# A gather-bound graph network: every row by GpSimd, node steps two groups apart, target lists behind x

## The chip, the cores and the metric

The kernel runs on one core of a Trainium2 chip. The metric is the device time of one execution in microseconds (us). One execution was also taken by the hardware profiler; its views are what the prediction works from. Engines: PE (TensorE matmul; PEld its weight loads), DVE (VectorE), ACT (ScalarE), POOL (GpSimd), SP (SyncE, which here only issues transfers).

## The reference

A pre-layernorm graph network with three message layers over 12500 nodes of 128 features and 212500 edges (sorted by target, self loops included):

```python
h = relu(layernorm(x))
h = h @ enc_w + enc_b;  h_list = [h]
for l in range(3):
    e = edge_attr @ edge_w[l] + edge_b[l]
    msg = relu(h_list[l][src] + e)
    agg = segment_sum(msg, dst, n_nodes)
    z = (1 + eps[l]) * h_list[l] + agg
    z = relu(z @ mlp_w1[l] + mlp_b1[l]) @ mlp_w2[l] + mlp_b2[l]
    h_list.append(relu(z))
return x + concatenate(h_list, 1) @ out_w + out_b
```

## The kernel before

**Head.** x comes in six parts (line 285, ACT's queue). DVE takes the statistics, POOL and ACT normalise (lines 405, 467), PE turns units of 4 x 128 nodes and multiplies by the encoder (lines 644, 653), DVE and ACT copy the rows out of PSUM (lines 834, 479), and SP stores each unit into the table `h_table` in device memory (line 298). Between these stores SP also loads the target lists `dst_n` and `dst_i`, the source indices `idx` and the lists of single rows `row_at` (lines 302 to 309, after stores 8, 10 and 12), and some parameters. After the loop DVE finds the span of targets of every group (`find_spans`, lines 838 to 842) and later a plan of which node unit may be computed in which half body (`find_units`, lines 844 to 886).

**Layers.** A layer has 1661 tiles of 128 edges, in 416 groups of 4 tiles (the last group has one), in 26 bodies of 16 groups. A slot of the ring `rows` holds a group, and there are 16 slots, so group g waits until group g - 16 has been summed (`agg_done`). For each group:

- POOL gathers h_table[src] for its tiles, one indirect DMA of 128 rows per tile (line 410). The code of POOL is written out, without a loop.
- The fourth tile of groups 13 and 14 of every body is fetched row by row instead. SP issues 48 rows of group 13 and 128 of group 14 (line 347), ACT the other 80 of group 13 (line 595); each is a transfer of 512 bytes whose address comes from a register that was loaded from `row_at`.
- PE makes the edge terms two groups ahead (`e_terms`, line 690) and later the window sums with a one-hot matrix (`sums`, line 694). DVE makes the one-hot matrix (line 937), adds edge terms to rows (line 951) and adds the window sums to `agg_t` (line 947). ACT applies relu (line 605). Each engine goes through the groups in order.
- A node unit (512 nodes) is computed inside a half body of 8 groups once all of its edges are in. Its steps hang behind fixed groups kk of the half: PE `node_z`, `node_h`, `node_out` behind the sums of kk = 1, 2, 3 (lines 713 to 734); ACT `relu_z`, `relu_h` and the store behind kk = 2, 3, 5; DVE `node_take` behind kk = 4 (lines 988 to 994). The last, partial unit of a layer comes after all groups, and its store (line 572) is what the first gather of the next layer waits for (`stored`).
- ACT loads the edge attributes of the next half body (line 583) and, in the last layer, stores the outputs (line 561).

There is also a far pass for groups whose targets span over 64 nodes; with these inputs it does not run.

Of the kernel before, what the change touches and what calls it, by code (L numbers as in the profile page):

```python
# [5 lines left out]
P = 128  # L6
# [15 lines left out]
SYNC_GROUP, SHARED_GROUP = 14, 13  # L22
SHARED_BY_SYNC = 48
CHUNK = 16
ACT_ROWS = 8
# [4 lines left out]
def gnn_kernel(nc, x_t, src_t, src_g, dst_t, dst_g, ea_t, enc_w, enc_b, edge_w, edge_b, w1, b1, w2, b2,  # L30
               eps, out_w, out_b, out, edges, nodes):
    f32, i32, u8 = mybir.dt.float32, mybir.dt.int32, mybir.dt.uint8
# [25 lines left out]
    assert REST == RING and EP % CHUNK == 0 and SHARED_BY_SYNC % CHUNK == 0  # L58
    assert (EP - SHARED_BY_SYNC) % ACT_ROWS == 0 and (EP - SHARED_BY_SYNC) // ACT_ROWS < SHARED_GROUP < SYNC_GROUP < RING - 1

# [3 lines left out]
    h_bytes = [h.rearrange("n d -> (n d)").bitcast(u8) for h in h_table]  # L64
# [3 lines left out]
    with ctx:  # L68
# [6 lines left out]
        def sems(name, n):  # L75
# [8 lines left out]
        far_attr = sb("far_attr", [KA, EP])  # L84
        row_at = sb("row_at", [2, (NFULL + 1) * EP], i32)
# [116 lines left out]
        row_at_in = sem("row_at_in")  # L202
        sync_fetched = sem("sync_fetched")
        shared_fetched = sem("shared_fetched")
# [11 lines left out]
            ("pool", nc.gpsimd), ("act", nc.scalar), ("pe", nc.tensor), ("dve", nc.vector), ("sp", nc.sync))}  # L216
# [71 lines left out]
        def table_row(l, eng, at):  # L288
            byte = eng.snap(at, donate=True, min_val=0, max_val=(NR * P - 1) * (D * 4))
            return h_bytes[l % 2][bass.ds(byte, D * 4)].rearrange("(a d) -> a d", a=1)  # L290

        @block.sync
        def _(sp):
            for i in range(NI):
# [6 lines left out]
                if i == 8:  # L301
                    sp.dma_start(dst_n, dst_g.rearrange("c (g e) -> c g e", g=GR)).then_inc(s_dst, 16)
                if i == 10:
                    sp.dma_start(dst_i, dst_t).then_inc(s_dst_t, 16)
                if i == 12:
                    sp.dma_start(idx[0:EP, :], src_t).then_inc(idx_in, 16)
                    for u, k in enumerate((SYNC_GROUP, SHARED_GROUP)):
                        of_group = src_g.rearrange("(b t) e -> b t e", t=RING * TG)[:, k * TG + TG - 1, :]
                        sp.dma_start(row_at[u:u + 1, :].rearrange("a (b e) -> a b e", e=EP), of_group.unsqueeze(0))\
                          .then_inc(row_at_in, 16)  # L310
                if i == 14:
                    sp.dma_start(encb[:, :], enc_b).then_inc(s_par, 16)
                    sp.dma_start(encb_row, enc_b.rearrange("d a -> a d")).then_inc(s_par, 16)
                    sp.dma_start(b1s[:, :], b1).then_inc(s_par, 16)
                    sp.dma_start(b2s[:, :], b2).then_inc(s_par, 16)
                if i == 18:
                    sp.wait_ge(s_zeroed, 4)
                    sp.dma_start(attr[0][0:KA - 1, :], ea_t[:, 0:HB * EP]).then_inc(attr_in[0], 16)
                if 0 <= i - (NI - TG - 2) < TG:
# [5 lines left out]
                      .then_inc(s_edgew, 16)  # L325
                if i == 16:
# [4 lines left out]
            named = itertools.count()  # L331
            for l in range(L):

                def far_pass():
                    with sp.Fori(0, NG) as g:
                        take(sp, f_next, 1)
                        sp.dma_start(far_idx[0:EP, :], src_t[:, bass.ds(g * TG, TG)]).then_inc(f_idx, 16)
                        sp.dma_start(far_attr[0:KA - 1, :], ea_t[:, bass.ds(g * EP, EP)]).then_inc(f_attr, 16)

                def fetch_rows(b, u, group, count, fetched):  # L340
                    for first in range(0, count, CHUNK):
                        with ExitStack() as held:
                            at = [held.enter_context(sp.register(f"sync_at{next(named)}")) for _ in range(CHUNK)]
                            sp.load(at, row_at[u:u + 1, bass.ds(b * EP + first, CHUNK)])  # L344
                            for i in range(CHUNK):
                                row = rows[first + i:first + i + 1, group, TG - 1, :]
                                sp.dma_start(row.bitcast(u8), table_row(l, sp, at[i])).then_inc(fetched, 16)  # L347

                def fetch_body(b):
                    def freed(group):  # L350
                        before = l * NG + group + 1 + S0 - RING
                        if not isinstance(b, int):
                            wait_apart(sp, agg_done, b * RING + before)
                        elif b or l:
                            sp.wait_ge(agg_done, b * RING + before)

                    freed(SHARED_GROUP)
                    fetch_rows(b, 1, SHARED_GROUP, SHARED_BY_SYNC, shared_fetched)
                    freed(SYNC_GROUP)
                    fetch_rows(b, 0, SYNC_GROUP, EP, sync_fetched)  # L360
# [738 lines left out]
```

## Time and profile before

| | us |
|---|---|
| median of 3 runs | 6132.52 (6131.39 to 6132.53) |
| profiled execution, its own time | 6132.69 |
| its span, first to last instruction | 6130.7 |
| POOL busy, of it | 4594.7 (75%) |
| PE busy, of it | 4774.5 (78%) |
| mean granted TensorE clock | 0.583 of 2.4 GHz |

A row of the page's costliest groups names line, engine and operation, output and input, count, busy time with the mean of one, and then the idle time of the engine just ahead of these instructions, with what ended most of it. "issue" means that the engine waited for nothing that the profile shows. In the timeline each row is a start, a length, engine, line and operation, and in brackets the idle time before it.

### The profile page before, as it was taken

Reading aid. Unit: us, or ns where it says so; the run is one execution under the profiler, and the core shown is the slowest. Engines: PE = TensorE matmul, PEld = TensorE weight load, DVE = VectorE, ACT = ScalarE, POOL = GpSimd, SP = SyncE. Lnnn points to the kernel's source line nnn. Section 1 sums busy time; section 2 is a strip of 40 time slices with the busy share of each in tenths; the row PEclk is TensorE's granted clock in tenths of the full one; section 3 lists DMA queues with packets and bytes.
Section 4 is the critical chain, followed back from the end, with each engine's and each line's share of the span. In section 5 each row is a group of like instructions: output and inputs, shape, how many; then the busy total and the mean of one; then the engine's idle time right before and its main releaser. Section 6 shows DMA issues by size and latency. Waiting matters only on the chain.

```text
span 6130.7 us, 99522 instructions
## 1 busy us (share of the span) xinstructions
PE 4774.5 (78%) x14396; PEld 2973.7 (49%) x14397; DVE 1649.4 (27%) x4169; ACT 991.6 (16%) x1597; POOL 4594.7 (75%) x4920
## 2 busy tenths in 40 slices
PE   7877777777777777777777777777777777777777
PEld 5544444444444444444444444444444444444444
DVE  6222222222222222222222222222222222222222
ACT  5111111111111111111111111111111111111111
POOL 7777777777777677777777777767777777777776
PEclk8555555555555555555555555555555555555555
DMA  4222222222222222222222222222222222222222
GB/s 144 65 65 65 65 65 65 65 65 65 65 64 64 63 64 65 65 64 65 65 65 65 63 65 65 65 63 64 65 65 65 63 65 65 65 65 64 65 65 61
DMA packets 226385, 408.03 MB, mean 67 GB/s; under 512 B 102514, under 2 KB 125302, under 8 KB 225318
## 3 DMA queue, kind: packets, MB, share of 16 engines
q0 software_dynamic: 154464, 316.65, 18.8%
q10 hardware_dynamic: 38176, 70.63, 3.9%
q1 hardware_dynamic: 33293, 16.92, 1.0%
q14 instruction: 436, 3.56, 0.2%
q8 instruction: 16, 0.26, 0.0%
HBM read 378.11 MB, written 25.69 MB: 66 GB/s over the span
## 4 chain that ended last, share of the span: by engine, by line
POOL 32%; PE 17%; issue 16%; SPq 16%; DMA 11%; DVE 3%; ACT 3%; ACTq 1%; DVEq 0%; POOLq 0%
POOL rows L410 32%; SPq L347 13%; PE bank L694 10%; DMA rows<-h_table,idx 10%; PE bank L690 5%; SPq L344 4%; DVE rows L951 3%; ACT rows L605 3%; ACTq L595 1%; PE bank L713 0%; PE bank L668 0%; PE bank L660 0%; PE bank L715 0%; ACTq L592 0%; DMA h_table<-rows 0%
## 5 line engine op out<-in xcount | busy, mean ns | idle before, releaser
L410 POOL DMA_INDIRECT rows<-h_table,idx x4827 | 4557.7, 944 | 1507.4 <-issue 1332.1
L694 PEld LDWEIGHTS bank<-onehot,rows 128*128 128x128 f32 x9966 | 2066.0, 303 | 2720.5 <-ACT rows L605 2598.3
L694 PE MATMUL bank<-onehot,rows 128*128 128x64 f32 x9966 | 2209.5, 397 | 1310.1 <-ACT rows L605 1299.7
L690 PE MATMUL bank<-edgew,attr 65*128 65x512 f32 x2496 | 2215.0, 999 | 8.8 <-DMA w2s<-w 8.8
L951 DVE TENSOR_TENSOR rows<-bank,rows 128x512 f32<-128x512 f32 x1248 | 860.1, 689 | 3452.7 <-DMA rows<-h_table,idx 3085.6
L605 ACT ACTIVATE rows<-rows 128x512 f32<-128x512 f32 x1248 | 783.2, 628 | 5051.6 <-DVE rows L951 4774.9
L690 PEld LDWEIGHTS bank<-edgew,attr 65*128 65x128 f32 x2496 | 658.5, 307 | 267.8 <-issue 267.8
L937 DVE TENSOR_TENSOR onehot<-bank,dst_rel 128x256 f32<-128x256 f32 x1248 | 516.6, 414 | 204.4 <-issue 204.4
L947 DVE TENSOR_TENSOR agg_t<-bank,agg_t 128x64 f32 x1248 | 270.3, 217 | 711.9 <-PE bank L694 711.6
L713 PE MATMUL bank<-agg_t,w1s 128*128 (+1 forms) x150 | 149.1, 1097 | 1.5 <-DVE agg_t L947 1.5
L734 PE MATMUL bank<-outw,h_t 128*128 128x128 f32 x588 | 149.6, 398 | 0.7 <-ACT h_t L556 0.7
L721 PE MATMUL bank<-hid,w2s 128*128 128x512 f32 x300 | 145.4, 608 | 0.0
L734 PEld LDWEIGHTS bank<-outw,h_t 128*128 128x128 f32 x588 | 142.3, 326 | 1.2 <-ACT h_t L556 1.2
L715 PE MATMUL bank<-agg_t,w1s 128*128 (+1 forms) x150 | 125.5, 935 | 0.0
L547 ACT ACTIVATE hid<-bank,b1s 128x512 f32<-128x512 f32 (+1 forms) x150 | 94.5, 667 | 21.2 <-PE bank L713 10.5
L715 PEld LDWEIGHTS bank<-agg_t,w1s 128*128 128x128 f32 x150 | 50.4, 336 | 74.9 <-issue 74.4
L721 PEld LDWEIGHTS bank<-hid,w2s 128*128 128x128 f32 x300 | 52.2, 196 | 37.1 <-issue 34.4
L994 DVE TENSOR_TENSOR out_acc<-bank,out_acc 128x512 f32 (+1 forms) x75 | 50.4, 672 | 17.6 <-PE bank L734 17.6
L556 ACT ACTIVATE h_t<-bank,b2s 128x512 f32<-128x512 f32 (+1 forms) x75 | 49.8, 664 | 22.2 <-PE bank L721 22.1
L988 DVE COPY h_n<-bank 128x512 f32<-128x512 f32 (+1 forms) x50 | 33.6, 673 | 62.5 <-PE bank L731 62.5
L405 POOL TENSOR_SCALAR rows<-out_acc,rstd,nmr 128x128 f32<-128x128 f32 x75 | 32.5, 451 | 15.1 <-DVE nmr L827 15.1
L713 PEld LDWEIGHTS bank<-agg_t,w1s 128*128 128x128 f32 x150 | 40.8, 332 | 2.0 <-issue 2.0
(85 smaller groups left out, 447.2 us busy)
## 6 DMA issues: line engine op xcount, KB each, us to landing
rows<-h_table SPq DMA_DIRECT2D x13728, 0.5 KB
rows<-h_table ACTq DMA_DIRECT2D x6240, 0.5 KB
rows<-h_table,idx POOLq DMA_INDIRECT x4827
attr<-ea_t ACTq DMA_DIRECT2D x155, 256.0 KB
h_table<-h_n ACTq DMA_DIRECT2D x48, 256.0 KB, 2.2
h_table<-rows SPq DMA_DIRECT2D x24, 256.0 KB, 2.6
out<-out_acc ACTq DMA_DIRECT2D x24, 256.0 KB, 2.3
out_acc<-x_t ACTq DMA_DIRECT2D x4, 1280.0 KB, 11.6
```

Source lines behind the costliest of these rows:

```text
L344: sp.load(at, row_at[u:u + 1, bass.ds(b * EP + first, CHUNK)])
L347: sp.dma_start(row.bitcast(u8), table_row(l, sp, at[i])).then_inc(fetched, 16)
L410: return g.indirect_dma_start(dst, None, h_table[l % 2], bass.IndirectOffsetOnAxis(ap=index, axis=0))
L605: nc.scalar.activation(part, part, ACT.Relu).then_inc(relued, 1)
L690: return nc.tensor.matmul(dst[0:EP, 0:tiles * D], cols, edgew[:, l, 0:tiles * D], start=True, stop=True)
L694: last = nc.tensor.matmul(dst[:, 0:WIN], rows[0:EP, slot, j, :], onehot[0:EP, hot_slot, j, :], start=(j == 0), stop=(j == tiles - 1))
L713: nc.tensor.matmul(zh_ps[:, 0:cols], w1s[:, 0:D], moving, start=True, stop=True).then_inc(z_done, 1)
L721: last = nc.tensor.matmul(zh_ps[:, 0:cols], w2s[:, c, :], hid[:, c, 0:cols], start=(c == 0), stop=(c == HC - 1))
L734: last = nc.tensor.matmul(zh_ps[:, j * D:(j + 1) * D], cols[:, j, :], outw[:, l + 1, :], start=True, stop=True)
L937: return v.tensor_tensor(onehot[0:EP, slot, 0:tiles, :], numbers[0:EP, :].unsqueeze(1).broadcast_to([EP, tiles, WIN]), dst_rel[0:EP, bass. ...
L947: return v.tensor_tensor(cols, ps[:, 0:WIN], cols, ALU.add)
L951: return v.tensor_tensor(part, ps[0:EP, 0:tiles * D].rearrange("p (t d) -> p t d", d=D), part, ALU.add)
```

## The change

1. Single-row transfers are gone: POOL gathers all four tiles of groups 13 and 14, too. `row_at`, `src_g`, the rows' semaphores, their waits on DVE and the scaling of `row_at` (line 884) go with them.
2. The steps of a node unit stand two groups apart: PE behind kk = 1, 3, 5, ACT behind 2, 4, 7, DVE behind 6.
3. `dst_n`, `dst_i` and `idx` are loaded on ACT's queue right behind x; the two reductions of `find_spans` run inside DVE's loop of row copies, behind steps 18 and 20.
4. SP loads the edge attributes (both halves of a body, each as its buffer is free) and stores the outputs of the last layer in a loop of its own, behind its loads. The far pass uses `attr[0]`.

```diff
 @block.sync, loop over the units of the table
-                if i == 8:
-                    sp.dma_start(dst_n, dst_g...).then_inc(s_dst, 16)
-                if i == 10:
-                    sp.dma_start(dst_i, dst_t).then_inc(s_dst_t, 16)
-                if i == 12:
-                    sp.dma_start(idx[0:EP, :], src_t).then_inc(idx_in, 16)
-                    ... row_at ...
                 if i == 18:
-                    sp.wait_ge(s_zeroed, 4)
-                    sp.dma_start(attr[0][0:KA - 1, :], ea_t[:, 0:HB * EP]).then_inc(attr_in[0], 16)
+                    sp.wait_ge(s_zeroed, 3)
 @block.sync, layers
-                def fetch_rows(b, u, group, count, fetched): ...
-                fetch_body(0)
-                with sp.Fori(1, NFULL) as b:
-                    fetch_body(b)
-                fetch_body(NFULL)
+                def load_attr(body, half):
+                    sp.dma_start(attr[half][0:KA - 1, :], ea_t[:, bass.ds((body * 2 + half) * (HB * EP), HB * EP)])\
+                      .then_inc(attr_in[half], 16)
+                sp.wait_ge(e_done, l * NG + S0)
+                load_attr(0, 0)
+                load_attr(0, 1)
+                with sp.Fori(1, NFULL) as c:
+                    for half in range(2):
+                        sp.wait_ge(e_done, c * RING + (l * NG + half * HB + S0 - HB))
+                        load_attr(c, half)
+                for half in range(-(-REST // HB)):
+                    sp.wait_ge(e_done, NFULL * RING + l * NG + half * HB + S0 - HB)
+                    load_attr(NFULL, half)
                 far_passes(sp, load_extra(sp), far_pass)
+            with sp.Fori(0, ND) as i:
+                sp.wait_ge(o_added, i + ((L - 1) * NU + 1 + N0))
+                sp.dma_start(out[...], out_acc[...]).then_inc(s_out, 16)
 @block.gpsimd
-                    if slot in (SYNC_GROUP, SHARED_GROUP):
-                        tiles = TG - 1
-                    elif tiles < TG:
+                    if tiles < TG:
 @block.scalar
+            act.dma_start(dst_n, dst_g...).then_inc(s_dst, 16)
+            act.dma_start(dst_i, dst_t).then_inc(s_dst_t, 16)
+            act.dma_start(idx[0:EP, :], src_t).then_inc(idx_in, 16)
             act.wait_ge(s_const, N_CONST)
...
-                        if kk == 1:
-                            load_next_attr(b, half)
-                        if kk in (2, 3, 5) and groups - half * HB >= HB:
+                        if kk in (2, 4, 7)[:3 if l < L - 1 else 2] and groups - half * HB >= HB:
                             with act.If(unit > 0):
-                        if k < (EP - SHARED_BY_SYNC) // ACT_ROWS:
-                            fetch_rows(b, SHARED_BY_SYNC + k * ACT_ROWS)
 @block.tensor
-                        if kk in (1, 2, 3) and groups - half * HB >= HB:
+                        if kk in (1, 3, 5) and groups - half * HB >= HB:
 @block.vector
-                dve.wait_ge(row_at_in, 32)
-                own(v.tensor_scalar(row_at[:, :], row_at[:, :], float(D * 4), None, ALU.mult))
...
+                if i == 18:
+                    find_end(0, ALU.min)
+                elif i == 20:
+                    find_end(1, ALU.max)
...
-                        if k in by_rows:
-                            wait_apart(dve, e_done, first_group + (k + 1 + S0))
-                            take(dve, by_rows[k], 16 * EP)
-                        dve.wait_ge(gathered[k], (b + (l * uses_of_slot(k) + 1)) * (16 * (TG - (k in by_rows))))
+                        dve.wait_ge(gathered[k], (b + (l * uses_of_slot(k) + 1)) * (16 * TG))
-                        if kk == 4 and groups - half * HB >= HB:
+                        if kk == 6 and groups - half * HB >= HB:
```

## Rows read from the trace of the kernel before

**Rows 1.** The page: busy time, and three of its costliest groups.
```profile
PE 4774.5 (78%) x14396; PEld 2973.7 (49%) x14397; DVE 1649.4 (27%) x4169; ACT 991.6 (16%) x1597; POOL 4594.7 (75%) x4920
...
L410 POOL DMA_INDIRECT rows<-h_table,idx x4827 | 4557.7, 944 | 1507.4 <-issue 1332.1
...
L694 PE MATMUL bank<-onehot,rows 128*128 128x64 f32 x9966 | 2209.5, 397 | 1310.1 <-ACT rows L605 1299.7
...
L951 DVE TENSOR_TENSOR rows<-bank,rows 128x512 f32<-128x512 f32 x1248 | 860.1, 689 | 3452.7 <-DMA rows<-h_table,idx 3085.6
```
**Rows 2.** Line 410 in layer 1: shortest, median, longest ns; idle us, times.
```profile
L410 POOL DMA_INDIRECT rows<-h_table,idx x1609: 940/944/961, 2085.6 to 4093.4; - x179
...
  PE bank L694: 69.3, 227
```
**Rows 3.** Timeline of POOL: first and last gather of layers 1 and 2.
```profile
2085.61 0.94 POOL L410 DMA_INDIRECT rows<-h_table,idx  x1 [13.81 <-issue]
...
4093.43 0.94 POOL L410 DMA_INDIRECT rows<-h_table,idx  x1 [0.31 <-issue]
4109.19 0.94 POOL L410 DMA_INDIRECT rows<-h_table,idx  x1 [14.82 <-issue]
...
6117.15 0.94 POOL L410 DMA_INDIRECT rows<-h_table,idx  x1 [0.30 <-issue]
```
**Rows 4.** First gathers (timeline), and the single-row transfers by line.
```profile
59.82 1.14 POOL L410 DMA_INDIRECT rows<-h_table,idx  x1 [6.77 <-DMA h_table<-rows]
61.26 0.94 POOL L410 DMA_INDIRECT rows<-h_table,idx  x1 [0.30 <-issue]
62.51 0.94 POOL L410 DMA_INDIRECT rows<-h_table,idx  x1 [0.30 <-issue]
...
L347 SPq DMA_DIRECT2D rows<-h_table x13728: 224/225/463, 92.3 to 6112.3; - x199
...
L595 ACTq DMA_DIRECT2D rows<-h_table x6240: 217/232/584, 124.9 to 6100.4; - x195
```
**Rows 5.** DVE's adds from 135 to 215 us; busy time from 3000 to 3080.
```profile
L951 DVE TENSOR_TENSOR rows<-bank,rows x22: 678/691/692, 135.5 to 214.6; 128x512 f32<-128x512 f32 x22
...
3000.00:3080.00 80.00, 63.19 (x189) 39.73 (x190) 20.40 (x53) 12.17 (x20) 60.47 (x65) 0.59 0.24 65
```
**Rows 6.** The page's DMA issues: count, size, median us from issue to landing.
```profile
out<-out_acc ACTq DMA_DIRECT2D x24, 256.0 KB, 2.3
```
**Rows 7.** Timeline at the end of layer 0: the last full unit, the drain.
```profile
2062.64 2.02 PE L734 MATMUL bank<-outw,h_t 128*128 128x128 f32 x8
...
2065.61 0.68 DVE L988 COPY h_n<-bank 128x512 f32<-128x512 f32 x1
...
2072.56 0.69 DVE L951 TENSOR_TENSOR rows<-bank,rows 128x512 f32<-128x512 f32 x1 [2.58 <-DMA rows<-h_table,idx]
...
2073.97 2.40 PE L694 MATMUL bank<-onehot,rows 128*128 128x64 f32 x10 [1.76 <-ACT rows L605]
```
**Rows 8.** The head: one piece of the chain, busy time from 50 to 55, timeline.
```profile
31.37 7.32 DMA h_table<-rows
...
50.00:55.00 5.00, 5.00 (x47) 5.00 (x46) 1.38 (x2) 3.72 (x9) 3.05 (x8) 1.00 0.80 280
...
36.06 6.45 POOL L405 TENSOR_SCALAR rows<-out_acc,rstd,nmr 128x128 f32<-128x128 f32 x15 [1.80 <-DVE nmr L827]
...
46.59 6.46 POOL L405 TENSOR_SCALAR rows<-out_acc,rstd,nmr 128x128 f32<-128x128 f32 x15 [4.08 <-DVE nmr L827]
...
58.75 2.29 DVE L839 TENSOR_REDUCE lo<-rows 104x4 f32<-104x2048 int32 x1
```
**Rows 9.** Timeline of DVE and POOL at the longest gather.
```profile
87.07 1.89 DVE L880 TENSOR_TENSOR dst_rel<-rows,onehot 128x1664 f32<-128x1664 int32 x1
87.59 3.41 POOL L410 DMA_INDIRECT rows<-h_table,idx  x1 [0.30 <-issue]
89.00 1.88 DVE L884 TENSOR_SCALAR row_at<-row_at 2x3328 int32<-2x3328 int32 x1
```

More of the change, by code:

```diff
@@ L329, in _ @@
                     sp.dma_start(outb[:, :], out_b.partition_broadcast(P)).then_inc(s_par, 16)
-            named = itertools.count()
             for l in range(L):
@@ L337, in far_pass @@
                         sp.dma_start(far_idx[0:EP, :], src_t[:, bass.ds(g * TG, TG)]).then_inc(f_idx, 16)
[L338 to L360, printed above, removed]
@@ L362, in _ @@
-                if l == 0:
-                    for u in range(4):
-                        sp.wait_ge(p_stored[u], (NI + 3 - u) // 4 * 16)
-                    sp.wait_ge(s_ready, 1)
-                else:
-                    sp.wait_ge(stored, l * NU * 16 + 16)
-                fetch_body(0)
-                with sp.Fori(1, NFULL) as b:
-                    fetch_body(b)
-                fetch_body(NFULL)
+                        sp.dma_start(attr[0][0:KA - 1, 0:EP], ea_t[:, bass.ds(g * EP, EP)]).then_inc(f_attr, 16)
@@ L530, in _ @@
             n_far = load_extra(act)
-            for u in range(4):
-                act.wait_ge(p_stored[u], (NI + 3 - u) // 4 * 16)
-            named = itertools.count()
             def load_weights(l):
@@ L577, in node_body @@
                     relu_h(i)
-                    (store if l < L - 1 else store_out)(i)
-                def load_next_attr(b, half):
-                    if isinstance(b, int) and half == 1:
-                        if l < L - 1:
-                            act.dma_start(attr[0][0:KA - 1, :], ea_t[:, 0:HB * EP]).then_inc(attr_in[0], 16)
-                    else:
-                        act.dma_start(attr[1 - half][0:KA - 1, :],
-                                      ea_t[:, bass.ds((b * 2 + half + 1) * (HB * EP), HB * EP)])\
-                           .then_inc(attr_in[1 - half], 16)
-                def fetch_rows(b, first):
-                    with ExitStack() as held:
-                        at = [held.enter_context(act.register(f"act_at{next(named)}")) for _ in range(ACT_ROWS)]
-                        act.load(at, row_at[1:2, bass.ds(b * EP + first, ACT_ROWS)])
-                        for i in range(ACT_ROWS):
-                            row = rows[first + i:first + i + 1, SHARED_GROUP, TG - 1, :]
-                            act.dma_start(row.bitcast(u8), table_row(l, act, at[i])).then_inc(shared_fetched, 16)
+                    if l < L - 1:
+                        store(i)
                 def edge_body(b, groups):
@@ L605, in edge_body @@
                         nc.scalar.activation(part, part, ACT.Relu).then_inc(relued, 1)
[L606 to L608 removed]
+                        if kk in (2, 4, 7)[:3 if l < L - 1 else 2] and groups - half * HB >= HB:
                             with act.If(unit > 0):
[L610 to L617 removed]
+                                (relu_z if kk == 2 else relu_h if kk == 4 else store)(unit_before(unit))
                 with act.Fori(0, NFULL) as b:
```

65 lines of the change are left out of this document (17 added, 48 removed).

## The prediction

> **What bounds the kernel now.** I read four views in this order. First the page's busy line: PE is busy 78% of the span and POOL 75% [rows 1], so busy shares alone leave two candidates. Second, what ended their idle time. Of PE's idle time ahead of the window sums L694, nearly all ends with ACT's relu, ACT follows DVE's add L951, and of DVE's 3452.7 us idle ahead of that add 3085.6 end when gathered rows land [rows 1]. So PE, ACT and DVE are one chain that is fed too slowly. POOL waits for nobody: of 1507.4 us idle, 1332.1 are "issue" [rows 1], some 0.3 us ahead of each gather, and the 69.3 us that layer 1 puts down to PE are 227 such gaps, 0.3 us each, named after a signal that had come long before [rows 2]. Third, the timeline of POOL [rows 3]: in layer 1 the first gather starts at 2085.61 and the last at 4093.43, and there are 1609 [rows 2], so (4093.43 - 2085.61) / 1608 = 1.2486 us each; layer 2 gives (6117.15 - 4109.19) / 1608 = 1.2487. A layer is one unbroken row of gathers, and a body of 16 groups, with 62 of them, takes 62 x 1.2487 = 77.4 us. Fourth, where POOL doesn't gather: the head up to 59.82 [rows 4], the drains of 13.81 and 14.82 us between layers, and a tail of 6130.7 - 6117.15 = 13.6 us [rows 3].
>
> **The single-row transfers.** They stand for the fourth gather of groups 13 and 14: 13728 on SP and 6240 on ACT [rows 4], 128 to a tile, so 156 tiles, which is 26 bodies x 2 groups x 3 layers. The change gives these tiles back to POOL: 4827 + 156 = 4983 gathers. POOL is the bound and its row has no hole that could take them, so all lie on the path: 156 x 1.2487 = **+194.8 us**. A body becomes 64 x 1.2487 = 79.9 us. What goes away is work beside the path: a row takes some 0.23 us of SP's or ACT's queue [rows 4], and taking it out brings nothing where POOL is last. Does a gather get cheaper without the rows beside it? SP's first one came at 92.3 us, and before that gathers started at 61.26 and 62.51, 1.25 us apart [rows 4], as in layers 1 and 2 with rows all the time. So I take no change; the two layers' means differ by 0.0001 us, which I widen to 0.0005: 2.5 us either way over 4983.
>
> **Can the consumers follow?** A group must pass in 4 x 1.2487 = 4.99 us. At the start of layer 0 they are behind and work without a pause for rows: DVE's adds then come 22 in 80 us [rows 5], 3.6 us a group and 57.6 a body, with no unit in that stretch. A unit, nearly one per body, has four PE steps of which one is 2.02 us [rows 7], by that some 8 us; that leaves 79.9 - 57.6 - 8 = 14 us over in a body. Later PE is busy 63.19 of 80 us [rows 5]. The steps of a node unit two groups apart (PE behind 1, 3, 5, ACT 2, 4, 7, DVE 6) cost nothing within a layer: 16 ring slots, 80 us of gathers, cover the order of the work. If that cover were gone, each unit would show on POOL as a wait over 0.3 us. The attribute loads move from ACT to SP, one per half body as its buffer is free, eight groups (40 us) ahead; SP has nothing else to do then. The output stores of the last layer move to SP, too, behind its last attribute load, 16 groups (80 us) before the end. Such a store takes 2.3 us from issue to landing [rows 6]; 24 one after the other are 55 us and end ahead of the tail. Zero, and at most 2 us if the last of them lands late.
>
> **The drains.** In the last half body of a layer a unit is computed. Before, PE's last step for it (L734, 2.02 us, and the turning ahead of it) was over by 2064.7, nine us ahead of the layer's last sums at 2073.97 [rows 7]. Now it sits directly ahead of the sums of group 14, and DVE's take of the unit (a 0.68 us copy and two more operations) directly ahead of the add of group 15. From the add at 2072.56 to the end of the last sums at 2076.37 pass 3.8 us [rows 7], and group 14 lands 5 us after group 13, so most of the step falls into the 1.2 us that are free there and into the 1.4 us that DVE and ACT need for group 14 next; at PE's lower clock 1 to 2 us stick out. I take +1.0 us for each drain and the tail, bounds 0 and 2.7 (the whole step): **+3.0**, 0 to 8.1. The store behind ACT's step 7 is only one issue, ahead of the last partial unit's.
>
> **The head.** The first gather waits for the last store into the table [rows 4]. Today the 832 KB lists stand on SP's queue between these stores; the chain has one store of 7.32 us there, against the usual 2 to 3, and POOL's last part of x waits 4.08 us for DVE where the part before waited 1.80 [rows 8]: 2.3 us too long. Behind x on ACT's queue the lists move earlier, beside the first few stores, which have four buffers to be late in. Against that stand three more issues on ACT ahead of its first root, and the two reductions of 2.3 us that move between DVE's row copies; DVE was busy only 1.38 of the 5 us from 50 to 55 [rows 8], so about 0.3 us of them overhang. I take **-2.0**, bounds -5 (the long store down to the usual) and +3 (no gain, ACT's three issues and the overhang on the path).
>
> **One gather that stands.** At 87.59 a gather takes 3.41 us instead of 0.94. DVE was then in L880 (to 88.96) and L884 (to 90.88), and the gather ended 0.12 us after L884 [rows 9]. L884, the scaling of the row list, is removed: **-1.9**, bounds -2.5 and 0 (if another gather is caught). The Trainium skill (SBUF — State Buffer, section "SBUF: two separate sides") says that a VectorE operation that takes both SBUF ports locks GpSimd out, so that its descriptors wait until that operation has ended. This gather agrees; the edge loop's operations don't show it, since no gather of layer 1 is over 0.961 us [rows 2]. By the rule the two moved reductions would hold POOL's normalising for 4.6 us if they were of that kind, and the time would be 6332; but the first gather, beside L839, took 1.14 us, only 0.2 over the rest [rows 4, 8].
>
> **The sum.** Span 6130.7 + 194.8 + 3.0 - 2.0 - 1.9 = 6324.6. The profiled execution took 6132.69, 2.0 us more than its span and 0.2 more than the median of 6132.52. So 6326.6, or **6327 us**, 3.2% slower. With all bounds one way: 6130.7 + 192.3 + 0 - 5 - 2.5 + 2 = 6317.5, and 6130.7 + 197.3 + 8.1 + 3 + 2 + 2 = 6343.
>
> **Rivals.** *The gathers get faster: not slower than before.* Mechanism: 19968 half-kilobyte transfers crowd the queues that the gathers' packets use, and without them POOL issues faster. It decides at 77.4 / 64 = 1.209 us per gather, 3.1% under today's; there the time is 6133, and with half of that gain 6230. For it: those transfers do go away. Against it: the same 1.25 us before the first row transfer [rows 4], and 0.940 to 0.961 us for every gather of layer 1 [rows 2]. Chance 0.03. The Trainium skill (Perfetto Trace Analysis, section "DMA Optimizations") says that small transfers carry overhead and that batching them helps, which pulls this way; its advice there to spread issuing over several engines where the making of descriptors is the bottleneck speaks against this change.
> *PE takes over.* If the spread steps make PE stand for ACT and ACT for DVE, each body must lose more than the 14 us over to pass POOL. At 17 us lost it is 78 x 3 = 234 more, some 6560; with half the loss only a drain gets longer. For it: the steps no longer run in one stretch, so PE may stay at its lower clock. Against it: 22 groups in 80 us at the start, and later 17 us free in 80 with units [rows 5]. Chance 0.03.
> *A longer head and longer drains.* ACT held by its own queue while x loads, and all stores slow beside the lists: 8 more in the head, and 3 more per drain, some 6344. Chance 0.07.
> *The change does not do what it says*, and fewer gathers are added: the code issues four per group, so 0.01.
>
> **How the numbers follow.** My forecast has 0.86. A measurement of this kernel can tell about 0.2%, 12 us, from no change. Only the first and the last rival reach faster or same: 0.02 faster, 0.02 same, 0.96 slower. The range is the sum's own bounds, a little wider below: 6316 to 6343.
>
> **What would show it.** POOL's L410 with 4983 instructions of 0.944 us and gaps of 0.3 us; no row transfers on SP or ACT; first to last gather of layer 1 in 1660 x 1.2487 = 2072.8 us; drains of 14 to 17 us; the first gather at 56 to 59 us; no gather over some 1.6 us. I am wrong if POOL's gaps end with PE's L694 and are over 0.3 us, or if the pace of a gather moves.

## The result, and the profile after

The changed kernel takes **6323.92 us** (median; 6322.91 to 6325.93), the kernel before 6132.86 us beside it on the same chip (6131.39 to 6135.36). The ratio is 1.0312, with a 95% interval of 1.03 to 1.0323: 3.1% slower. The forecast was 6327, so it is 3.1 us off, and it is less good than that looks: three of its smaller terms were off by 1.5 to 6 us, two of them with the wrong sign, and they cancelled.

The page of the changed kernel: busy time, three of the costliest groups, two of the DMA issues. Columns as in [rows 1, 6].

```profile
PE 4879.1 (77%) x14396; PEld 3030.9 (48%) x14397; DVE 1635.1 (26%) x4168; ACT 998.5 (16%) x1597; POOL 4748.6 (75%) x5075
...
L365 POOL DMA_INDIRECT rows<-h_table,idx x4983 | 4711.3, 945 | 1549.6 <-issue 1249.9
...
L618 PE MATMUL bank<-onehot,rows 128*128 128x64 f32 x9966 | 2212.2, 397 | 1407.8 <-ACT rows L537 1407.6
...
L878 DVE TENSOR_TENSOR rows<-bank,rows 128x512 f32<-128x512 f32 x1248 | 860.9, 690 | 4184.5 <-DMA rows<-h_table,idx 4153.8
...
attr<-ea_t SPq DMA_DIRECT2D x156, 256.0 KB, 3.8
...
out<-out_acc SPq DMA_DIRECT2D x24, 256.0 KB, 3.1
```

L365 is the gather that was L410: 156 more of them, each as long as before. L618 is PE's window sums (was L694) and L878 is DVE's add (was L951), with the same counts and the same length. What DVE waits for gathered rows has grown from 3085.6 us [rows 1] to 4153.8, but that is mostly a change of name: DVE's idle time as a whole (span less busy) has grown by 213 us, from 4481 to 4694, about as much as the span. In the kernel before, DVE also waited for the single rows, all in layer 0 and up to 16.4 us at a time. Its add, with what ended its idle time there (us, times):

```profile
L951 DVE TENSOR_TENSOR rows<-bank,rows x1248: 279/691/693, 123.2 to 6120.6; 128x512 f32<-128x512 f32 x179
...
  DMA rows<-h_table: 246.9, 26
```

These 26 waits are gone, and they had cost no time: in neither kernel is a gap between two gathers of a layer longer than 0.32 us. The consumers wait, and POOL feeds them.

The gathers of layer 1 (shortest, median, longest in ns; then the idle time and what ended it), against [rows 2]:

```profile
L365 POOL DMA_INDIRECT rows<-h_table,idx x1661: 940/945/962, 2151.6 to 4226.3; - x185
...
  issue: 416.3, 1366
  PE bank L618: 89.6, 294
  DMA h_table<-h_n: 11.7, 1
```

The gaps that carry PE's name are again 0.3 us each (89.6 / 294), and the longest gap inside a layer is 0.31 us: POOL still waits for nobody. The timeline of POOL, first and last gather of each layer, against [rows 3, 4]:

```profile
61.97 1.14 POOL L365 DMA_INDIRECT rows<-h_table,idx  x1 [6.93 <-DMA h_table<-rows]
...
2138.98 0.95 POOL L365 DMA_INDIRECT rows<-h_table,idx  x1 [0.30 <-issue]
2151.64 0.95 POOL L365 DMA_INDIRECT rows<-h_table,idx  x1 [11.72 <-DMA h_table<-h_n]
...
4226.27 0.94 POOL L365 DMA_INDIRECT rows<-h_table,idx  x1 [0.30 <-issue]
4240.47 0.94 POOL L365 DMA_INDIRECT rows<-h_table,idx  x1 [13.25 <-DMA h_table<-h_n]
...
6315.01 0.95 POOL L365 DMA_INDIRECT rows<-h_table,idx  x1 [0.30 <-issue]
```

From these six rows and those of before the whole difference of the two spans can be counted off; a drain is taken here from the start of a layer's last gather to the start of the next layer's first.

| stretch | before, us | after, us | difference |
|---|---|---|---|
| up to the first gather | 59.82 | 61.97 | +2.2 |
| the three rows of gathers | 6026.82 | 6226.18 | +199.4 |
| the two drains | 14.75 + 15.76 | 12.66 + 14.20 | -3.7 |
| last gather to the end | 13.55 | 14.09 | +0.5 |
| span | 6130.7 | 6329.1 | +198.4 |

This profiled execution took 6330.93 us, 7.0 more than the median of its kernel, while that of before stood at its median. So the profiles show 198.2 us of difference where the medians show 191.1. Most of that is in the pace: in layer 1 it is (4226.27 - 2151.64) / 1660 = 1.2498 us a gather, against 1.2486 before. The experiments tell whether the change makes it so.

### The profile page after: what moved, and what is told of

The parts are those of the page before. It is cut to its first block, busy times and chain, and to the rows that moved or that the text cites. A ratio compares the mean times of both kernels' runs of the same rounds, so it can differ in the third digit from the quotient of the medians.

```text
span 6329.1 us, 55984 instructions
## 1 busy us (share of the span) xinstructions
PE 4879.1 (77%) x14396; PEld 3030.9 (48%) x14397; DVE 1635.1 (26%) x4168; ACT 998.5 (16%) x1597; POOL 4748.6 (75%) x5075
## 4 chain that ended last, share of the span: by engine, by line
POOL 39%; PE 24%; issue 15%; DMA 14%; DVE 5%; ACT 4%; DVEq 0%; POOLq 0%; SPq 0%; ACTq 0%
POOL rows L365 39%; PE bank L618 15%; DMA rows<-h_table,idx 14%; PE bank L614 8%; DVE rows L878 4%; ACT rows L537 3%; PE bank L637 0%; PE bank L639 0%; PE bank L592 0%; PE bank L584 0%; DVE onehot L735 0%; DMA h_table<-rows 0%; PE bank L645 0%; PE bank L577 0%; DVEq L944 0%
## 5 line engine op out<-in xcount | busy, mean ns | idle before, releaser
L365 POOL DMA_INDIRECT rows<-h_table,idx x4983 | 4711.3, 945 | 1549.6 <-issue 1249.9
L618 PEld LDWEIGHTS bank<-onehot,rows 128*128 128x128 f32 x9966 | 2077.5, 304 | 2805.6 <-ACT rows L537 2662.0
L618 PE MATMUL bank<-onehot,rows 128*128 128x64 f32 x9966 | 2212.2, 397 | 1407.8 <-ACT rows L537 1407.6
L878 DVE TENSOR_TENSOR rows<-bank,rows 128x512 f32<-128x512 f32 x1248 | 860.9, 690 | 4184.5 <-DMA rows<-h_table,idx 4153.8
L645 PE MATMUL bank<-hid,w2s 128*128 128x512 f32 x300 | 242.0, 955 | 0.0
L645 PEld LDWEIGHTS bank<-hid,w2s 128*128 128x128 f32 x300 | 80.4, 295 | 67.4 <-issue 64.8
L639 PEld LDWEIGHTS bank<-agg_t,w1s 128*128 128x128 f32 x150 | 50.3, 335 | 74.9 <-issue 74.4
L655 PE MATMUL bank<-ident,h_t 128*128 128x128 f32 x196 | 50.7, 411 | 1.3 <-ACT h_t L509 1.3
L655 PEld LDWEIGHTS bank<-ident,h_t 128*128 128x128 f32 x196 | 40.8, 248 | 2.8 <-ACT h_t L509 2.8
```

The lines of the kernel that those rows point to most:

```text
L365: return g.indirect_dma_start(dst, None, h_table[l % 2], bass.IndirectOffsetOnAxis(ap=index, axis=0))
L618: last = nc.tensor.matmul(dst[:, 0:WIN], rows[0:EP, slot, j, :], onehot[0:EP, hot_slot, j, :], start=(j == 0), stop=(j == tiles - 1))
L639: nc.tensor.matmul(zt_ps[:, 0:cols], w1s[:, D:2 * D], moving, start=True, stop=True).then_inc(z_done, 1)
L645: last = nc.tensor.matmul(zh_ps[:, 0:cols], w2s[:, c, :], hid[:, c, 0:cols], start=(c == 0), stop=(c == HC - 1))
L878: return v.tensor_tensor(part, ps[0:EP, 0:tiles * D].rearrange("p (t d) -> p t d", d=D), part, ALU.add)
```

## The experiments

The theory is that the 156 added gathers are the whole result, and that steps, lists and queues are worth a few us each. The rivals are those of the prediction: the gathers get faster without the row transfers, another engine becomes the bound, the head or the drains carry a share. Each run is compared with the kernel before on the same chip.

**Does a gather cost less without row transfers?** The changed kernel without the two tiles of each body that POOL had been given: nothing gathers them, and their slots keep old values.

```diff
 @block.gpsimd
-                    if tiles < TG:
+                    if slot in (13, 14):
+                        tiles = TG - 1
+                    elif tiles < TG:
...
 @block.vector
-   dve.wait_ge(gathered[k], (b + (l * uses_of_slot(k) + 1)) * (16 * TG))
+   dve.wait_ge(gathered[k], (b + (l * uses_of_slot(k) + 1)) * (16 * (TG - (k in (13, 14)))))
```

> The changed kernel, with the fourth tile of groups 13 and 14 of every body not gathered at all (that part of the computation is left out, its slots keep old values); no single-row transfers either. Theory A (POOL's issuing is the bound and single rows beside it cost it nothing): 156 gathers fewer, so 156 x 1.2487 = 195 us less than the changed kernel, about 6129, with 1.2487 us from gather to gather as before the change. Rival (single rows beside them make gathers slower): a pace clearly below 1.2487, at 1.21 a time near 5940. Also seen here: the changed kernel's profile shows 1.2497 per gather; if that belongs to four gathers in every group, it goes back to 1.2486 here; if it varies from execution to execution, it can be either.

Measured: 6138.6 us beside 6136.36, ratio 1.0004 (0.9994 to 1.0014). The gathers of its layer 1:

```profile
L365 POOL DMA_INDIRECT rows<-h_table,idx x1609: 940/944/1067, 2089.8 to 4097.2; - x179
```

That is (4097.2 - 2089.8) / 1608 = 1.2484 us each, with no row transfer anywhere, against 1.2486 beside 19968 of them. The rival that gathers get faster, which needed 1.209, falls. A small effect can't be told from the spread between executions: with row transfers the pace of layers 1 and 2 is 1.2486 to 1.2496 in three profiles, without them 1.2482 to 1.2498 in eight. All parts of the change but the added gathers are in this kernel, and together they come to nothing that can be measured.

**Part 1 alone.** The kernel before, and POOL makes all gathers (the row lists are still loaded and scaled).

```diff
 @block.sync
...
-                fetch_body(0)
-                with sp.Fori(1, NFULL) as b:
-                    fetch_body(b)
-                fetch_body(NFULL)
 @block.gpsimd
-                    if slot in (SYNC_GROUP, SHARED_GROUP):
-                        tiles = TG - 1
-                    elif tiles < TG:
+                    if tiles < TG:
 @block.scalar
...
-                        if k < (EP - SHARED_BY_SYNC) // ACT_ROWS:
-                            fetch_rows(b, SHARED_BY_SYNC + k * ACT_ROWS)
 @block.vector
...
-                            take(dve, by_rows[k], 16 * EP)
-                        dve.wait_ge(gathered[k], ... * (16 * (TG - (k in by_rows))))
+                        dve.wait_ge(gathered[k], ... * (16 * TG))
```

> The kernel before with part 1 of the change alone: POOL gathers all four tiles, no single-row transfers; node steps and loads of lists as before. Theory A: + 195 us, 6328 against 6133, first gather at 59.8 us as before. If the drains were shortened by taking the rows out and not by the node steps, they are about 12.7 and 14.2 us here from last to first gather start, as in the changed kernel, against 14.8 and 15.8 before.

Measured: 6325.89 us beside 6136.36, ratio 1.0308 (1.0291 to 1.0325), +189.5 us, which is within the interval of the whole change. Layer 1:

```profile
L400 POOL DMA_INDIRECT rows<-h_table,idx x1661: 940/945/957, 2150.3 to 4223.5; - x185
```

(4223.5 - 2150.3) / 1660 = 1.2489 us. With this run and the one before it, the result sits in part 1, from both sides.

**The steps two groups apart, alone**, in the kernel before:

```diff
 @block.scalar
-                        if kk in (2, 3, 5) and groups - half * HB >= HB:
+                        if kk in (2, 4, 7) and groups - half * HB >= HB:
...
 @block.tensor
-                        if kk in (1, 2, 3) and groups - half * HB >= HB:
+                        if kk in (1, 3, 5) and groups - half * HB >= HB:
...
 @block.vector
-                        if kk == 4 and groups - half * HB >= HB:
+                        if kk == 6 and groups - half * HB >= HB:
```

> The kernel before with part 2 alone: the steps of a node unit two groups apart. As forecast: +1 us in each drain and the tail, +3 in all, 6136. Rival, from the trace of the changed kernel: the last step of a unit directly ahead of the drain keeps PE at its higher clock there, so each drain gets shorter by 0.5 to 1 us, about 6131.

Measured: 6137.24 us beside 6136.36, ratio 1.0002 (0.9992 to 1.0011). Drains 15.50 and 15.24 us and tail 14.25, together 44.99 against 44.06 in the kernel before: +0.9 us in all three, where the prediction put +3.0. The rival that the steps shorten the drains falls, too.

**The lists behind x, alone**, in the kernel before (with the two reductions inside DVE's loop):

```diff
 @block.sync
-                if i == 8:
-                    sp.dma_start(dst_n, dst_g...).then_inc(s_dst, 16)
-                if i == 10:
-                    sp.dma_start(dst_i, dst_t).then_inc(s_dst_t, 16)
                 if i == 12:
-                    sp.dma_start(idx[0:EP, :], src_t).then_inc(idx_in, 16)
...
 @block.scalar
+            act.dma_start(dst_n, dst_g...).then_inc(s_dst, 16)
+            act.dma_start(dst_i, dst_t).then_inc(s_dst_t, 16)
+            act.dma_start(idx[0:EP, :], src_t).then_inc(idx_in, 16)
 @block.vector
...
+                if i == 18:
+                    find_end(0, ALU.min)
+                elif i == 20:
+                    find_end(1, ALU.max)
```

> The kernel before with part 3 alone: target lists and indices on ACT's queue behind x, the two reductions between the row copies. As forecast: first gather 2 us earlier, at 57.8, time about 6131. Rival, from the trace of the changed kernel: the lists keep all DMA engines busy to 30 us, the early stores of the table land late, and the first gather comes at 62 us, 2 us later than before, time about 6135.

Measured: 6139.14 us beside 6136.36, ratio 1.0004 (0.9994 to 1.0014). The time can't tell it, but the timeline can: the first gather is 3.2 us later than in [rows 4].

```profile
63.03 1.14 POOL L405 DMA_INDIRECT rows<-h_table,idx  x1 [7.08 <-DMA h_table<-rows]
```

**The lists back on SP**, in the changed kernel: the reverse of the run above, with the reductions left in DVE's loop.

```diff
 @block.sync
+                if i == 8:
+                    sp.dma_start(dst_n, dst_g...).then_inc(s_dst, 16)
+                if i == 10:
+                    sp.dma_start(dst_i, dst_t).then_inc(s_dst_t, 16)
+                if i == 12:
+                    sp.dma_start(idx[0:EP, :], src_t).then_inc(idx_in, 16)
 @block.scalar
-            act.dma_start(dst_n, dst_g...).then_inc(s_dst, 16)
-            act.dma_start(dst_i, dst_t).then_inc(s_dst_t, 16)
-            act.dma_start(idx[0:EP, :], src_t).then_inc(idx_in, 16)
```

> The changed kernel with part 3 half undone: the target lists and indices back on SP's queue between the stores of the table; the two reductions stay between the row copies. If the lists behind x are what made the head longer (they fill the DMA engines to 30 us, and the early stores land late), the first gather comes at 59.5 to 60 us again against 62.0, and the time is 2 us under the changed kernel's. If the two reductions or ACT's three issues made it longer, the first gather stays near 62.

Measured: 6332.36 us beside 6146.16, ratio 1.0303 (1.0286 to 1.0321). On the chip of this run and the next three the kernel before itself took 6133 to 6148 us from one execution to another, so there the ratio counts and not the time. Its first gather:

```profile
60.69 1.14 POOL L371 DMA_INDIRECT rows<-h_table,idx  x1 [6.97 <-DMA h_table<-rows]
```

In the seven profiles with the head of the changed kernel the first gather starts between 61.77 and 62.40; with the lists on SP's queue it is 1.1 to 1.7 us sooner than that, and still 0.9 later than in the kernel before. So by these single profiles the place of the lists is the larger part of the loss in the head. That the 0.9 is due to the reductions was not tried by itself.

**The steps close again**, in the changed kernel:

```diff
 @block.scalar
-                        if kk in (2, 4, 7)[:3 if l < L - 1 else 2] and groups - half * HB >= HB:
+                        if kk in (2, 3, 5)[:3 if l < L - 1 else 2] and groups - half * HB >= HB:
...
 @block.tensor
-                        if kk in (1, 3, 5) and groups - half * HB >= HB:
+                        if kk in (1, 2, 3) and groups - half * HB >= HB:
...
 @block.vector
-                        if kk == 6 and groups - half * HB >= HB:
+                        if kk == 4 and groups - half * HB >= HB:
```

> The changed kernel with part 2 undone: node steps behind groups 1, 2, 3 (ACT 2, 3, 5, DVE 4). If the drains of 12.7 and 14.2 us come from the four tiles in groups 13 and 14, they stay within 1 us of that, and the time within 2 us of the changed kernel's. If the last step directly ahead of the drain matters (forecast: it costs 1 us a drain), they fall by about 1 us each.

Measured: 6337.38 us beside 6146.16, ratio 1.0311 (1.0294 to 1.0328); drains 13.41 and 14.49 us, against 12.66 and 14.20 with the steps apart. The steps don't set the drains.

**The attribute loads held until the layer's last unit is added**, near the end of the drain, in the changed kernel, since SP issues two loads of 256 KB for the next layer just ahead of a layer's last gathers:

```diff
                 sp.wait_ge(e_done, l * NG + S0)
+                sp.wait_ge(o_added, l * NU + N0)
                 load_attr(0, 0)
```

> The changed kernel with SP's loads of the next layer's first two attribute blocks held back until the last unit of the layer is added, so that their 512 KB do not run beside the last gathers. If that collision costs the second drain its extra 1.5 us (rows of group 14 landed 2.3 us after the last gather's start there, against 1.3 in the first drain), both drains are about 12.5 us. If it costs nothing, they stay at 12.7 and 14.2, or the first edge terms come later and nothing changes in the gathers.

Measured: 6334.19 us beside 6146.16, ratio 1.0306 (1.0288 to 1.0323); drains 13.82 and 13.73. One is longer, one shorter; nothing is gained.

**Half a gather, half the cost?** The changed kernel gathers only 64 rows of group 13's fourth tile and 32 of group 14's.

```diff
+    n = {13: 64, 14: 32}.get(slot, EP) if t % TG == TG - 1 else EP
-    gather(l, rows[0:EP, slot, t % TG, :], idx[0:EP, t:t + 1]).then_inc(gathered[slot], 16)
+    gather(l, rows[0:n, slot, t % TG, :], idx[0:n, t:t + 1]).then_inc(gathered[slot], 16)
```

> The changed kernel with 64 of 128 rows in the fourth gather of group 13 and 32 of 128 in that of group 14 (the other rows are left out and keep old values). What a gather costs: if POOL works row by row, 0.944 us falls to some 0.5 and 0.3 us, a body to about 79.9 - 0.4 - 0.65 = 78.8 us and the time by 80 us; handing some rows of a tile to SP or ACT would then pay. If the cost is per instruction, these gathers take 0.94 us as well and the time stays at the changed kernel's: then only whole tiles can be taken off POOL.

Measured in one execution: 6332.56 us, among the 6323 to 6338 us of the three variants above with all rows on that chip. In the timeline of POOL the gathers of fewer rows come once a body, every 80 us:

```profile
2542.78 0.91 POOL L365 DMA_INDIRECT rows<-h_table,idx  x1 [0.30 <-issue]
...
2547.76 0.87 POOL L365 DMA_INDIRECT rows<-h_table,idx  x1 [0.30 <-issue]
```

64 rows take 0.91 us, 32 rows 0.87, and 128 rows 0.945, plus the gap of 0.30 ahead of each. The price is almost all one of instructions, not of rows. The two shorter gathers save at most 0.11 us a body, 9 us in all, and even that doesn't show in the time: only whole gathers can be taken off POOL with profit.

**Where do the shorter drains come from?** In the ten profiles so far every drain was 12.7 to 14.5 us with 64 gathers in a body, and 14.7 to 17.3 with 62. In this run the changed kernel leaves out the fourth tiles of groups 5 and 6, far from the layer's end.

```diff
-                    if tiles < TG:
+                    if slot in (5, 6):
+                        tiles = TG - 1
+                    elif tiles < TG:
...
```

> The changed kernel without the fourth gather of groups 5 and 6 of every body, instead of those of 13 and 14 (the two tiles are left out of the computation), so a body has 62 gathers and no rows come from elsewhere. It asks what made the drains shorter in the changed kernel. Theory 'last groups': a layer ends with the groups 13, 14 and 15; where 13 and 14 have four gathers each, PE, ACT and DVE get 5 us for each and are less behind at the last gather. Then the drains (start of a layer's last gather to start of the next layer's first) are 12.5 to 14.5 us, as in the changed kernel. Rival 'count': whatever goes with 62 gathers in a body (the code, the pace of the whole body) makes the drains 14.7 to 17.3 us, as in the kernel before and in the run without the fourth tiles of 13 and 14. The step from the last store's issue to the first gather, 2.9 us in kernels with 62 gathers and 2.0 in those with 64, goes the same way: 2.0 by the first, 2.9 by the second. Both: 4827 gathers, a span of 6125 to 6140 us.

Measured in one execution: span 6130.1 us, drains 14.93 and 15.32. The theory of the last groups falls, and the rival holds. Its timeline from the last unit's store to the first gather:

```profile
2083.84 0.35 ACTq L522 DMA_DIRECT2D h_table<-h_n  x1
2086.75 0.94 POOL L365 DMA_INDIRECT rows<-h_table,idx  x1 [13.98 <-issue]
```

and the same place in the changed kernel:

```profile
2149.65 0.35 ACTq L520 DMA_DIRECT2D h_table<-h_n  x1
...
2151.64 0.95 POOL L365 DMA_INDIRECT rows<-h_table,idx  x1 [11.72 <-DMA h_table<-h_n]
```

2.91 us against 1.99. All drains of all twelve kernels fall into these two classes, whatever else was changed in them:

| | kernels | last store to first gather | last gather to end of its sums |
|---|---|---|---|
| 62 gathers in a body | 6 | 2.90 to 2.94 | 5.5 to 6.7 (7.0 to 8.0 in one) |
| 64 gathers in a body | 6 | 1.99 to 2.00 | 4.9 to 6.3 |

In the first class the gap ends with "issue", in the second with the store's landing: in the first, POOL is not ready to start at once when the wait is over. POOL's code is written out, so its length differs between the classes; that this is the cause is a guess that no run isolates.

**The one with 7 to 8 us** is the first run of this section. There DVE's last full add came late while the attribute loads were under way; this run holds the loads back, with the edit of the held loads above; they are then issued 13 us behind the layer's last gather, after the last unit's store.

> The run without the fourth tiles of groups 13 and 14 (left out of the computation), and SP's attribute loads for the next layer held until DVE has added the outputs of the last unit but one. In that run the add of group 14 came 5.4 us after its last gather had started, while two attribute loads of 256 KB were under way. Theory 'collision': the loads delay the last rows; held back, group 14's add comes 2.6 to 3.5 us after its gather, and the drains are 14.5 to 15.5 us instead of 17.25 and 16.23. Rival 'not the loads': the add still comes over 4.5 us after the gather, and the drains stay at 16 to 17.3 us. Span 6128 to 6137 us either way.

Measured in one execution: span 6131.2 us, drains 15.32 and 14.99 instead of 17.25 and 16.23. The end of layer 0 without the hold and with it:

```profile
2070.45 1.12 SPq L311 DMA_DIRECT2D attr<-ea_t  x2
...
2071.26 0.94 POOL L365 DMA_INDIRECT rows<-h_table,idx  x1 [0.30 <-issue]
...
2076.72 0.69 DVE L880 TENSOR_TENSOR rows<-bank,rows 128x512 f32<-128x512 f32 x1 [5.43 <-DMA rows<-h_table,idx]
```

```profile
2070.75 0.94 POOL L366 DMA_INDIRECT rows<-h_table,idx  x1 [0.30 <-issue]
...
2073.38 0.69 DVE L881 TENSOR_TENSOR rows<-bank,rows 128x512 f32<-128x512 f32 x1 [1.78 <-DMA rows<-h_table,idx]
```

From the start of group 14's last gather to its add pass 5.46 us with the loads and 2.63 without; in layer 1 it is 4.43 and 4.01. In layers 0 and 1 of the other ten kernels it is 2.6 to 4.0 us. So 5.46 stands out, and so does the sum of the two drains, 33.5 us against 30.0 to 30.7 in the other kernels with 62 gathers: the loads do delay the last rows where they are issued 2.1 us ahead of the layer's last gather (2072.51). The 0.4 us of layer 1, where it is 3.2 us, is no more than the spread. In the changed kernel they come 5.7 and 4.5 us ahead, and holding them gained nothing.

## Why the prediction was right or wrong

**The bound (right).** POOL's row of gathers sets the time. Its gaps are 0.3 us, whoever they name, none inside a layer over 0.31. That DVE waited up to 16.4 us for single rows in the kernel before, which the prediction's reading of L951 left out (246.9 us), changes nothing of it: POOL did not wait there, either.

**The gathers (right).** +194.8 was put down. 156 x 1.2498 is 195.0 at the pace of the profile after, and part 1 alone gives +189.5 between medians, the whole change +191.1. Row transfers gone bring POOL nothing that the spread of the pace would show (1.2484 without them, 1.2486 beside them). By the Trainium skill (Perfetto Trace Analysis, section "DMA Optimizations") small transfers carry overhead; here that overhead lay on queues that POOL did not wait for.

**The width of the pace (too narrow).** I widened 1.2487 by 0.0005 because two layers of one execution agreed to 0.0001. Two layers of one execution say little of two executions: in layers 1 and 2 of the eleven profiles without shortened gathers the pace lies between 1.2482 and 1.2498. The changed kernel has 1.2498 and 1.2497, and its variants with the same gathers (lists on SP, steps close, loads held) 1.2482 and 1.2483, so it isn't the change. Over 4983 gathers the 0.0015 us between them are 7.5 us, about what the profiled execution is above its median. The range held for the median, and my ±2.5 us for this term did not.

**Consumers follow (right).** DVE, ACT and PE add nothing within a layer; PE doesn't take over. (The 3.6 us a group are 22 adds over 80 us; the starts of [rows 5] give 79.1 / 21 = 3.77, and so 11 to 12 us over in a body, not 14.)

**The head (wrong sign).** -2.0 was forecast, and it was +2.2 (the bounds, -5 to +3, held it); the first gather, forecast at 56 to 59 us, starts at 61.97. The failed step is "beside the first few stores, which have four buffers to be late in". The busy time by stretch tells it (its window and length, busy time of PE, PEld, DVE, ACT and POOL with counts, granted clock, DMA share, GB/s), here of the changed kernel:

```profile
15.00:20.00 5.00, 4.31 (x35) 3.70 (x33) 3.12 (x13) 3.52 (x9) 3.26 (x8) 1.00 1.02 375
20.00:25.00 5.00, 3.30 (x29) 3.08 (x28) 4.92 (x22) 1.23 (x4) 5.00 (x13) 1.00 1.01 314
25.00:30.00 5.00, 3.08 (x24) 2.71 (x24) 0.78 (x5) 2.98 (x8) 0.31 (x1) 1.00 0.95 376
```

and of the kernel before, where the DMA engines were less than half busy in the same stretch (the lists came there from 30 us on):

```profile
20.00:25.00 5.00, 4.05 (x37) 4.04 (x37) 4.85 (x23) 4.21 (x10) 5.00 (x13) 1.00 0.43 163
25.00:30.00 5.00, 4.12 (x34) 3.54 (x32) 3.24 (x11) 3.15 (x8) 3.37 (x9) 1.00 0.42 157
```

Behind x the lists keep the DMA engines full for ten more microseconds, and the first stores into the table stand among them. The longest piece of the chain of waits of the changed kernel is one of those stores:

```profile
18.71 11.21 DMA h_table<-rows
```

The long store was 7.32 us before [rows 8] and is 11.21 now: it was not removed, it moved forward and grew. Four buffers were not enough for it. The timeline shows what stood behind it, ACT's and DVE's copies and then POOL's normalising:

```profile
24.84 0.59 ACT L435 COPY rows<-bank 128x512 f32<-128x512 f32 x1 [2.98 <-DMA h_table<-rows]
...
30.94 0.69 DVE L758 COPY rows<-bank 128x512 f32<-128x512 f32 x1 [5.06 <-DMA h_table<-rows]
...
32.13 6.64 POOL L360 TENSOR_SCALAR rows<-out_acc,rstd,nmr 128x128 f32<-128x128 f32 x15 [6.82 <-DVE nmr L751]
```

DVE's copy waits in the same queue as its statistics, so POOL's next part of x waited 6.82 us, once; the two parts after it waited 1.57 and 1.60 us, where before one had waited 4.08 [rows 8]. The gain that I counted is there, and the new loss is larger: ahead of its last four parts POOL waited 11.73 us in all, against 10.00 before, which is 1.7 of the 2.2 us. The moved reductions did not hold POOL, the case for which the prediction put 6332: both ran beside its last part, which took 6.50 us against 6.46 [rows 8].

```profile
48.55 6.50 POOL L360 TENSOR_SCALAR rows<-out_acc,rstd,nmr 128x128 f32<-128x128 f32 x15 [1.60 <-DVE nmr L751]
50.54 2.28 DVE L762 TENSOR_REDUCE lo<-rows 104x4 f32<-104x2048 int32 x1
...
53.51 2.28 DVE L762 TENSOR_REDUCE lo<-rows 104x4 f32<-104x2048 int32 x1
```

The profile of before held the warning: I read the columns of the stretch where the lists stood, and not those of the stretch to which they moved.

**The drains and the tail (wrong sign).** +3.0 was forecast, -3.1 measured (-2.1, -1.6, +0.5); the bound of 0 below did not hold. The step "PE's last step sits directly ahead of the sums of group 14" is as the timeline of the changed kernel shows it:

```profile
2139.77 1.95 PE L658 MATMUL bank<-outw,h_t 128*128 128x128 f32 x8
...
2141.02 0.63 ACT L537 ACTIVATE rows<-rows 128x512 f32<-128x512 f32 x1 [3.91 <-DVE rows L878]
...
2141.70 1.10 PE L618 MATMUL bank<-onehot,rows 128*128 128x64 f32 x8
```

PE ends the step at 2141.72 and takes the sums at once, ACT having made the rows ready by 2141.65: hidden, as far as can be seen. What the steps cost alone was +0.9 for all three places together, no more than two drains of one kernel differ by. The term that I didn't have is the other one: 0.9 us less between the last store and the first gather, in each drain, which goes with 64 gathers in a body. The only sign of it in the profile of before is that its drains end with "issue" [rows 3] and not with the store's landing. The rest is 1.1 us in the first drain and 0.6 in the second, of which 0.6 and 0.4 lie up to the end of the sums and 0.5 and 0.2 in the last partial unit behind them. For that unit the busy time by stretch, of the kernel before and then of the changed one, shows a higher granted clock, 0.70 against 0.50 (1.0 is 2.4 GHz, 0.5 is 1.2):

```profile
2076.37:2082.68 6.31, 5.14 (x14) 3.39 (x14) 0.69 (x3) 1.42 (x3) 0.00 (x0) 0.50 0.01 1
...
2143.87:2149.65 5.78, 4.58 (x14) 2.71 (x14) 0.68 (x3) 1.42 (x3) 0.00 (x0) 0.70 0.12 45
```

In the 24 drains of all kernels this stretch takes 5.73 to 6.32 us, in both classes, with the steps close or apart, so I count it as spread and not as a part of the change. The 0.6 and 0.4 up to the end of the sums are less than the two drains of one kernel differ by (4.89 and 6.09 us here). "Drains of 14 to 17 us", counted by POOL's idle time, are 11.72 and 13.25.

**The long gather (size).** -1.9 was forecast, for L884 gone, with 0 as the bound if another gather is caught, and "no gather over some 1.6 us". Two others were caught, and both are over 1.6. DVE's and POOL's timelines of the changed kernel:

```profile
75.49 1.45 DVE L784 TENSOR_TENSOR rows<-later_lo,ends 1x1248 f32<-1x1248 f32 x1
...
82.54 1.89 DVE L805 TENSOR_TENSOR dst_rel<-rows,onehot 128x1664 f32<-128x1664 int32 x1
```

```profile
75.92 1.83 POOL L365 DMA_INDIRECT rows<-h_table,idx  x1 [0.30 <-issue]
...
83.06 2.19 POOL L365 DMA_INDIRECT rows<-h_table,idx  x1 [0.30 <-issue]
```

They last 0.89 and 1.25 us over 0.94, 2.1 in all; before it was 2.47 for the one at 87.59 [rows 9] and 0.1 for another, so the term is -0.4. L805 is the old L880 and L784 was there before, too; which gathers they catch depends on when the row of gathers started. The two gathers end 0.81 and 0.82 us after the DVE operation beside them. Both operations have two inputs in SBUF. For these the Trainium skill (SBUF — State Buffer, section "SBUF: two separate sides") has the lock only against a GpSimd operation that reads SBUF, and it reports a probe in which tensor_copy stalled a DMA and tensor_tensor did not. Here two of them did hold a gather, which is an indirect transfer with its indices in SBUF; whether the reading of the indices is what waits, no run isolates.

**Attribute loads and output stores on SP (cost right, timing not).** Zero was forecast. The stores now take 3.1 us each. They overlap, which the prediction's 55 us did not count on: 23 are issued 0.89 us apart from 6231.62 to 6251.25. The 24th is not ahead of the tail; it waits for its unit and is issued at 6317.87, but that is still 9 us ahead of the last partial store, at 6327.00, with which the kernel ends. The loads cost nothing that a run could take back here; in the kernel without the fourth tiles, where they fall closer to the layer's end, the two drains had 3.2 us of them (17.25 + 16.23 against 15.32 + 14.99).

**The sum.** Off by +4.2 (head), -6.1 (drains and tail) and +1.5 (long gather), the small terms nearly cancel. That is luck. The 2 us that then remain to the median are within the spread of the pace. What is right about 6327 is one product, 156 x 1.2487, and that the rest stayed small.

## What to carry to other kernels

Where one engine's unbroken row of instructions sets the time, count instructions: work that two other queues did beside it, in nearly 20000 small transfers, cost nothing that could be measured, even where the engine behind waited 16 us for it, and two gathers of 64 given back cost 3.1%. Before a load is moved to an earlier place, read the DMA share of the place it moves to, and ask what is stored there while it lands. And take the width of a term that is multiplied 5000 times from several executions, not from two stretches of one.

## What the runs showed of the hardware that was not expected

- An indirect gather costs POOL nearly the same whatever it fetches: 0.945 us for 128 rows, 0.91 for 64, 0.87 for 32, and 0.30 ahead of each.
- The pace of the gathers differs between executions, 1.2482 to 1.2498 us, with the same gathers in the code, and neither the row transfers nor any part of the change goes with it. The cause stays open.
- From the last store to the first gather pass 2.9 us in all kernels with 62 gathers in a body and 2.0 in all with 64. The cause stays open.
- A gather that was issued while DVE worked in L784 or L805 ended 0.81 or 0.82 us after that operation, as if nearly all of its work (0.94 us when undisturbed) began only then.
